# Normalisations and gates inverted as exponentials of logarithms, an unrolled linear attention, and paired steps in the softmax over heads

**Profiler page.** How to read it: one execution, slowest core, us unless ns; L and a number is a source line. 1 busy time by engine, 2 the same in 40 slices (tenths; PEclk the granted TensorE clock), 3 DMA queues, 4 the chain that set the end, 5 groups by cost and what they waited for, 6 DMA issues and landing times. The chain is left out here.

```text
span 2799.2 us, 36055 instructions
## 1 busy us (share of the span) xinstructions
PE 2478.7 (89%) x13989; PEld 949.5 (34%) x13989; DVE 1985.2 (71%) x1660; ACT 1554.3 (56%) x1906; POOL 1003.4 (36%) x496
## 2 busy tenths in 40 slices
PE   5999899999989977485999999999999999987696
PEld 3444444444444433232222222222222222224353
DVE  4545645455454614734999999999999999977767
ACT  1333343333334333135988898889988999842111
POOL 0676676767668660000222222222222222211111
PEclk7999999999999989777999999999999999998798
DMA  2010100001010010004011111111011110100000
GB/s 73 20 25 13 35 16 21 19 18 25 20 28 16 17 47 36 0 5 81 12 16 16 15 25 16 16 16 25 14 15 16 15 14 15 16 17 0 1 0 16
DMA packets 214161, 56.59 MB, mean 20 GB/s; under 512 B 196976, under 2 KB 208368, under 8 KB 213360
## 3 DMA queue, kind: packets, MB, share of 16 engines
q1 hardware_dynamic: 213136, 54.21, 9.8%
q10 hardware_dynamic: 864, 0.20, 0.0%
HBM read 29.06 MB, written 4.19 MB: 12 GB/s over the span
## 5 line engine op out<-in xcount | busy, mean ns | idle before, releaser
L855 POOL TENSOR_TENSOR hs_exps<-hs_exps,hs_r_total 128x2048 f32<-128x2048 f32 x64 | 291.8, 4559 | 937.3 <-ACT hs_r_total L1012 937.3
L511 ACT ACTIVATE aa_probs<-aa_slot 128x1024 f32<-128x1024 f32 (+1 forms) x320 | 286.5, 895 | 545.6 <-PE aa_slot L442 313.4
L539 POOL TENSOR_TENSOR aa_den<-aa_den,aa_probs 128x1024 f32<-128x1024 f32 (+3 forms) x264 | 526.3, 1994 | 138.9 <-ACT aa_probs L511 113.6
L994 ACT ACTIVATE hs_rounded<-hs_slot 128x1024 bf16<-128x1024 f32 x512 | 492.6, 1054 | 49.1 <-PE hs_slot L912 49.1
L1002 ACT ACTIVATE hs_exps<-hs_slot 128x1024 f32<-128x1024 f32 x512 | 474.1, 1040 | 4.2 <-PE hs_slot L912 3.8
L1065 DVE TENSOR_TENSOR hs_exps<-hs_exps,hs_total 128x2048 f32<-128x2048 f32 x192 | 427.7, 2283 | 64.4 <-ACT hs_total L1009 64.4
L912 PE MATMUL hs_slot<-l1a_q_stack,l1a_k_tile 48*128 48x512 bf16 x2048 | 358.4, 388 | 25.2 <-PEq L688 18.4
L603 DVE TENSOR_REDUCE aa_part_max<-aa_slot 128x2 f32<-128x1024 f32 (+3 forms) x288 | 298.1, 1085 | 100.6 <-PE aa_slot L419 100.4
L904 PE MATMUL hs_slot<-hs_maxima,net_w_neg_ident_bf 128*128 128x512 bf16 x1024 | 296.9, 384 | 36.3 <-DVE hs_maxima L1048 36.3
L455 PE MATMUL aa_acc_y<-aa_probs,aa_values 128*64 128x512 f32 (+3 forms) x1280 | 303.9, 553 | 0.0
L1056 DVE TENSOR_TENSOR hs_part_sums<-hs_exps 128x2048 f32<-128x2048 f32 x128 | 287.2, 2284 | 7.6 <-ACT hs_exps L1002 7.6
(11 more groups left out here) (204 smaller groups left out, 2918.0 us busy)
## 6 DMA issues: line engine op xcount, KB each, us to landing
aa_across_swapped<-aa_across SPq DMA_DIRECT2D x128, 128.0 KB, 2.3
l1a_k_tile<-part_scratch SPq DMA_DIRECT2D x756, 16.0 KB
l_w_ff_tw<-in_ff_tw SPq DMA_DIRECT2D x2, 2048.0 KB, 9.9
l1a_v_padded<-l1a_v_by_token SPq DMA_DIRECT2D x256, 16.0 KB, 2.0
part_scratch<-ph_parts SPq DMA_DIRECT2D x8, 384.0 KB, 3.7
l1a_q_stack<-part_scratch SPq DMA_DIRECT2D x48, 64.0 KB
trig_w_trig<-in_trig SPq DMA_DIRECT2D x1, 2048.0 KB, 8.2
aa_weights<-in_aa_pairs SPq DMA_DIRECT2D x8, 192.0 KB, 2.5
```

The lines of the kernel that those rows point to most:

```text
L511: nc.scalar.activation(probs_of(step[2:])[:, :, a:], sl[:, :, a:], ACT.Exp, scale=1.0 / 8.0).then_inc(act_read, 1)
L539: nc.gpsimd.tensor_tensor(dst, dst, src, ALU.add).then_inc(added, 1)
L855: nc.gpsimd.tensor_tensor(e, e, rtot[:, None, :].broadcast_to([P, 4, CW]), ALU.mult).then_inc(pool_scaled, 1)
L994: nc.scalar.activation(rounded[:, g % 2, places(j)], slot[:, no % SLOTS], ACT.Copy).then_inc(read, 1)
```

**Starting point.**

| What | us |
|---|---|
| median of three runs | 2813.86 |
| profiled execution, its own time | 2801.0 |
| its span in the trace | 2799.2 |
| TensorE busy in the span | 2478.7 (89%) |
| VectorE busy | 1985.2 (71%) |
| ScalarE busy | 1554.3 (56%) |
| GpSimd busy | 1003.4 (36%) |
| 1700 to 2100 us, all in the softmax over heads (22 groups): TensorE, VectorE, ScalarE busy | 388.6, 376.7, 360.3 |
| a normalisation late in the span | 2562.7 to 2575.3 |
| gated projections | 2575.6 to 2615.6 |
| linear attention | 2615.9 to 2761.4 |
| its 15 tiles between the turnings of the second and of the last key tile, 14 steps | 2635.02 to 2738.87, 7.4 each |

**Reference program.**

```python
def _layernorm(x):                     # before each block, and once more inside the gated one: nine in all
    m = mean(x); v = mean((x - m) ** 2)
    return (x - m) / sqrt(v + EPS)

# softmax over the 16 heads, for every pair of query and key
scores = einsum('bqnd,bknd->bnqk', q, k) / sqrt(8)
attn = softmax(scores, axis=1)
out = einsum('bnqk,bknd->bnqd', attn, v)

# gated linear attention, 16 heads of 8 features
gate_norm = sigmoid(linear(x, gate_w, gate_b)); gate_norm = gate_norm / (mean(gate_norm) + 1e-5)
q = elu(q * gate_norm) + 1; k = elu(k * gate_norm) + 1
out_num = q . cumsum(k v^T); out_den = q . cumsum(k) + 1e-5
out = out_num / out_den
```

**Patch.** A normalisation centres with one product (identity less 1/128), takes the variance of each token on all partitions, and inverts its root as exp(-0.5 ln(var + eps)) on ScalarE. In the softmax over heads TensorE fills two slots and then does eight heads' values by turns, the part sums are added down to four tiles instead of five in two steps, and GpSimd scales five heads instead of four. The gated projections invert the gate's mean by ln and exp on ScalarE, which also does the part below zero; GpSimd pads the values there. The linear attention is unrolled, its four score products run over 32 rows each, ScalarE spreads the queries and inverts the denominator of each tile by ln and exp, and the output projections are made inside the loop over tiles.

```diff
+                def centre(c):
+                    nc.tensor.matmul(cen[:, c], const["centre"][:], x[:, chunk(c)],
+                                     start=True, stop=True).then_inc(norm.centred, 1)
+                def variance(c):
+                    nc.tensor.matmul(var[:, c], const["mean"][:], sq[:, chunk(c)], start=True,
+                                     stop=True).then_inc(norm.var, 1)
+                centre(0)
+                centre(1)
+                for c in range(NC):
+                    if c + 2 < NC:
+                        centre(c + 2)
+                    variance(c)
...
+                nc.scalar.preload_act_table_set("natural_log_exp_and_others")
+
                 def square(c):
                     act.wait_ge(norm.centred, b + c + 1)
-                    nc.scalar.activation(sq[:, chunk(c)], cen[:, chunk(c)], ACT.Square).then_inc(norm.squared, 1)
+                    nc.scalar.activation(sq[:, chunk(c)], cen[:, c], ACT.Square).then_inc(norm.squared, 1)
                 def root(c):
                     act.wait_ge(norm.var, b + c + 1)
-                    nc.scalar.activation(std[:, c], var[:, c, 0:4], ACT.Sqrt, bias=const["eps"][:]).then_inc(norm.std, 1)
+                    nc.scalar.activation(log[:, chunk(c)], var[:, c], ACT.Ln, bias=const["eps"][:]).then_inc(norm.logged, 1)
+                    act.wait_ge(norm.logged, b + c + 1)
+                    nc.scalar.activation(rstd[:, chunk(c)], log[:, chunk(c)], ACT.Exp, scale=-0.5).then_inc(norm.rooted, 1)
                 square(0)
-                for c in range(1, NC):
-                    square(c)
-                    root(c - 1)
-                root(NC - 1)
+                square(1)
+                for c in range(NC):
+                    if c + 2 < NC:
+                        square(c + 2)
+                    root(c)
...
+                    dve.wait_ge(norm.rooted, b + c + 1)
+                    nc.vector.tensor_tensor(out[:, chunk(c)], cen[:, c], rstd[:, chunk(c)],
                                             ALU.mult).then_inc(norm.out, 1)
...
-        ADDS = 3
+        ADDS = 4
+        POOL_HEADS = 5
...
-                    e = ex[:, g % 2, 4 * POOL_QUAD:4 * POOL_QUAD + 4]
-                    nc.gpsimd.tensor_tensor(e, e, rtot[:, None, :].broadcast_to([P, 4, CW]),
...
-                    if r == POOL_QUAD:
+                    if r >= POOL_QUAD:
                         pe.wait_ge(pool_scaled, g + 1)
-                    else:
+                    if r != POOL_QUAD:
...
-                def sum_first(g):
-                    pe.wait_ge(added, ADDS * g + 2)
-                    if g:
+                def sum_half(g, half):
+                    pe.wait_ge(added, ADDS * g + 3 + half)
+                    if g and half == 0:
                         pe.wait_ge(copied, g)
                         pe.wait_ge(scaled, len(DVE_QUADS) * g)
-                    for i in (3, 7):
-                        nc.tensor.matmul(total[:], const["ident"][:], part[:, i], start=(i == 3), stop=False)
-                def sum_rest(g):
-                    pe.wait_ge(added, ADDS * g + 3)
-                    for i in range(3):
-                        last = nc.tensor.matmul(total[:], const["ident"][:], part[:, i], start=False, stop=(i == 2))
-                    last.then_inc(totalled, 1)
+                    for i in (2 * half, 2 * half + 1):
+                        last = nc.tensor.matmul(total[:], const["ident"][:], part[:, i], start=(i == 0), stop=(i == 3))
+                    if half:
+                        last.then_inc(totalled, 1)
                 for j in range(SL):
                     fill("R", 0, j)
...
                     if g + 1 < GROUPS:
                         for j in range(SL):
                             fill("E", g + 1, j)
-                    for j in range(HALF):
+                    for j in range(0, HALF, 2):
                         if g + 2 < GROUPS:
                             fill("R", g + 2, HALF + j)
+                            fill("R", g + 2, HALF + j + 1)
                         if g >= 0:
                             values(g, j)
+                            values(g, j + 1)
                     for j in range(HALF):
                         if g + 3 < GROUPS:
                             fill("R", g + 3, j)
-                        if j == 1 and g + 1 < GROUPS:
-                            sum_first(g + 1)
+                        if j == 2 and g + 1 < GROUPS:
+                            sum_half(g + 1, 0)
                     if g + 1 < GROUPS:
-                        sum_rest(g + 1)
+                        sum_half(g + 1, 1)
...
-                    nc.vector.tensor_tensor(part[:, 0:3], part[:, 0:3], part[:, 4:7], ALU.add).then_inc(added, 1)
+                    for i in (0, 2):
+                        nc.vector.tensor_tensor(part[:, i:i + 2], part[:, i:i + 2], part[:, i + 4:i + 6],
+                                                ALU.add).then_inc(added, 1)
 
                 def scale_heads(g):
                     dve.wait_ge(inverted, g + 1)
                     for r in DVE_QUADS:
-                        e = ex[:, g % 2, 4 * r:4 * r + 4]
-                        nc.vector.tensor_tensor(e, e, total[:, None, :].broadcast_to([P, 4, CW]),
+                        first = 4 * POOL_QUAD + POOL_HEADS if r > POOL_QUAD else 4 * r
+                        e = ex[:, g % 2, first:4 * r + 4]
+                        nc.vector.tensor_tensor(e, e, total[:, None, :].broadcast_to([P, 4 * r + 4 - first, CW]),
...
+                nc.scalar.preload_act_table_set("natural_log_exp_and_others")
+                for c in range(NC):
+                    act.wait_ge(mean_ps, c + 1)
+                    nc.scalar.activation(log_mean[:, chunk(c)], ps[:, c], ACT.Ln, bias=const["eps"][:]).then_inc(logged, 1)
+                    act.wait_ge(logged, c + 1)
+                    nc.scalar.activation(rsum[:, chunk(c)], log_mean[:, chunk(c)], ACT.Exp, scale=-1.0).then_inc(inverted, 1)
                 for i, (m, c) in enumerate(items):
+                    act.wait_ge(lin_done, i + 1)
+                    if i >= 2:
+                        act.wait_ge(ex_done, i - 1)
+                    nc.scalar.activation(low[:, m], lin[:, m, chunk(c)], ACT.Relu, scale=-1.0).then_inc(low_done, 1)
                     act.wait_ge(low_done, i + 1)
-                    nc.scalar.activation(ex[:, m, chunk(c)], low[:, m, chunk(c)], ACT.Exp).then_inc(ex_done, 1)
+                    nc.scalar.activation(ex[:, m, chunk(c)], low[:, m], ACT.Exp, scale=-1.0).then_inc(ex_done, 1)
...
-                    dve.wait_ge(mean_ps, c + 1)
-                    nc.vector.tensor_scalar(gsum[:, chunk(c)], ps[:, c], EPS, None, ALU.add).then_inc(mean_in, 1)
-                    dve.wait_ge(mean_in, c + 1)
-                    nc.vector.reciprocal(rsum[:, chunk(c)], gsum[:, chunk(c)]).then_inc(inverted, 1)
...
+                for c in range(NC):
+                    gained_by_norm(c)
+                for c in range(NC):
+                    normed_gate(c)
+                    linear(2 * c)
+                    linear(2 * c + 1)
+                    if c == 1:
+                        for g in range(4):
+                            values(g)
+                    if c >= 2:
+                        elu(2 * c - 4)
+                        elu(2 * c - 3)
+                for i in range(4, len(items)):
+                    elu(i)
...
+                def scores(t):
+                    if t % 4 == 0:
+                        pe.wait_ge(spread, t + 4)
+                    if t:
+                        pe.wait_ge(masked, 2 * t)
+                    for j in range(4):
+                        rows = slice(32 * j, 32 * j + 32)
+                        last = nc.tensor.matmul(qk[:, j], k[rows, tile(t)], q_spread[rows, t].rearrange("p r q -> p (r q)"),
+                                                start=True, stop=True, tile_position=(32 * j, 0))
+                    last.then_inc(qk_ps, 1)
...
+                def attend(t):
+                    b = t % 2
+                    pe.wait_ge(st_out, t + 1)
+                    if t >= 2:
+                        pe.wait_ge(scaled, t - 1)
+                    for m in range(2):
+                        nc.tensor.matmul(nd_ps[:, b, tile(m)], state[:, b, tile(m)], q[:, tile(t)],
+                                         start=(m == 0), stop=False, skip_group_check=True)
+                    pe.wait_ge(masked, 2 * t + 2)
+                    for m in range(2):
+                        for pos in range(HEADS):
+                            j = pos % 4
+                            h = pos // 4 + 4 * j
+                            lhs = v_pad[:, t, pos] if m == 0 else w["ones_pad"][:, pos]
+                            last = nc.tensor.matmul(nd_ps[32 * j:32 * j + 32, b, tile(m)], lhs, prod[:, b, h],
+                                                    start=False, stop=(pos >= 12), skip_group_check=True)
```

(153 more changed lines are left out.)

197 lines of the change are left out of this document (36 added, 161 removed).

**Outcome.** New time over old: 0.9528, so faster.

The changed kernel takes 2676.02 us (median of four runs, 2673.07 to 2679.05) against 2810.38 us before (2795.91 to 2817.29): a ratio of 0.9528, 95% interval 0.9488 to 0.9569. The forecast was 2710 us, 2665 to 2750, so the change gave 134 us where 104 were expected.

A forecast was written before the change was run, and what follows sets the result against it. Time was split into four places, with no engine alone bounding the softmax over heads, where a group is half a ring. Savings 16 + 53 + 13 + 22 = 104 us, so 2814 - 104 = 2710 us, range 2665 to 2750.

The forecast's parts named there:

- Linear attention, forecast 53 us: Linear attention: score products side by side save 38 us over 16 tiles, late reciprocals leaving the tail 15 us more.
- the new score products at 1.1 us: Linear attention: four score products of 32 rows each run side by side in about 1.1 us instead of 3.67.
- a tile at 5 us: Linear attention: a tile, repeating every 7.4 us before, was estimated at 5 us, saving 38 us over 16.
- late reciprocals: Linear attention's tail: four reciprocals of 3.35 us each leave it, saving 15 us.
- Gated projections, forecast 13 us: Gated projections: the gate's reciprocals, 3.35 us each on the path, become two ScalarE passes of about 0.63 us: 13 us.
- Softmax over heads, forecast 16 us: Softmax over heads: the ring loses 0.45 us, a group half of it, 0.25 us over 64 groups: 16 us saved.
- a ring of TensorE's work, the inversion and VectorE's work: Softmax over heads: no engine alone sets the end; a group of about 18.2 us is half of this ring.
- a wait for ScalarE: Softmax over heads: filling two slots at once waits for ScalarE to read the older slot, about 0.5 us a group.
- the longer last add on VectorE: Softmax over heads: VectorE gives up one head's scaling, 0.57 us, but splits its last add: a wash.
- Normalisations, forecast 22 us: Nine normalisations: each falls from 12.6 us to about 10.3 us, twelve ScalarE passes chaining behind the first product: 22 us.
- hardly anything for a low clock: Normalisations: only "a little more saved where the clock is low", without a size of its own.

**Why the prediction was right, and where it was too small.**

**The cause of the gain.** The linear attention gave most, 59.5 us (145.5 to 86.0). Its tile was paced by TensorE, whose four score products over 128 rows took 3.67 us of 7.4; over 32 rows each, side by side, they take 1.14. With these products alone put back to 128 rows (a stand-in for the time; its sums run over four heads), the kernel took 2715.4 us instead of 2676.0 and the stage 121.7 us instead of 86.0. The nine normalisations gave 37.5 us (140.0 to 102.5), the softmax over heads 19.7 (1208.0 to 1188.3) and the gated projections 13.7 (40.0 to 26.3).

The Trainium skill, "TensorE: Matmul & The Clock Gate", section "Measured speedup vs the span model", gives 3.07 times for four products of 32 rows and 512 columns side by side. The traces agree: 3.67 to 1.14 us is 3.2 times.

**Linear attention, forecast 53 us, measured 59.5.** The forecast had put the new score products at 1.1 us and a tile at 5 us, 2.4 us saved in each of 16 tiles. The first was right; a tile took 4.71 us on average, 4.23 where it neither turns keys nor projects, because the products, the masked values and the state follow one another on TensorE without a wait. From the first state product to the fifteenth the stage saved 37.9 us, where 14 tiles at 5 us would have given 34. The start of the stage, up to the first state product, took 13.1 us instead of 21.6, 8.5 less for the forecast's other two tiles. The other part, 15 us for late reciprocals that leave the tail, was right in kind and a little large: from the fifteenth state product to its end the stage lasted 20.0 us before and 6.9 after. The place behind the loop was most of the reciprocals' price, for with reciprocals of 0.95 us in each tile instead of exponentials the stage grew by only 5.4 us of the 15.2 that they take, and about 1.6 of those 5.4 are one stretch at 1.2 GHz.

**Gated projections, forecast 13 us, measured 13.7.** Four reciprocals of 3.35 us stood on VectorE's path, with TensorE idle for 13.8 us behind them; they are gone. No run isolated this stage; the agreement of term and trace is all that is shown.

**Softmax over heads, forecast 16 us, measured 19.7.** The forecast took a group for half of a ring of TensorE's work, the inversion and VectorE's work, so that half of any saving shows: half of 0.45 us over 64 groups. That is 14 us; the forecast rounded the half up to 0.25 and got 16. The half was tested from one side: VectorE given back one head to scale, 0.53 us a group, made a group 0.24 us longer (18.35 against 18.11) and the kernel 2693.7 us. The forecast also charged the pairs, two slots filled at once, with a wait for ScalarE; TensorE does wait 0.53 us there. Turned back to one slot and four heads by turns, with all the rest of the change kept, a group took 18.00 us and the kernel 2667.7 us. The pairs of the change's title bring nothing, then. Of the 0.31 us that a group saved (18.42 to 18.11), the fifth head on GpSimd is 0.24. The forecast had set that head off against the longer last add on VectorE, which did come out so (0.53 us less, 0.60 more). The sum with one product less, that longer add included, is left with about 0.12 to 0.18 us by subtraction; no run shows it alone.

**Normalisations, forecast 22 us, measured 37.5: the term that was mis-sized.** The forecast read one normalisation at 2.4 GHz (12.6 us), set 10.3 us against it and multiplied by nine, with hardly anything for a low clock. At 2.4 GHz it was nearly right, 12.7 to 10.0 us. But three of the nine had been 19.4 us long, TensorE busy 18.3 of them, in the two whose clock is wholly on record at a mean of 0.59 of full speed; they became 12.2, 12.8 and 12.6. The old form was a chain through TensorE, so at 1.2 GHz its products doubled on the path, and the clock fell back within it: in the one behind the channel attention it had risen to 2.4 GHz, and fell after sixteen records of one-column products, a pause of 0.40 us and one product of 512 columns, and stayed low to the end. The new one waits for TensorE only in its first half, and then is paced by ScalarE's passes of 0.6 to 0.7 us, which are as long at either clock. These three save 20.7 us, more than half of the 37.5. Which normalisations meet the low clock is in part chance: with the old ones put back into the changed kernel the first took 14.4 us and the seventh 18.1, where the kernel before had 19.4 and 12.7. The nine together came to 140 us both times, and the kernel took 2708.6 us; with the new form they came to 102 to 106 us in five traces, so 34 to 38 us is what the runs support.

**What the forecast left out.** The untouched stages became 5.8 us longer. Of these, 1.7 us are settled: TensorE idles for 3.26 us while ScalarE and VectorE finish a normalisation, where it had idled for 1.12, and the channel attention then begins at 1.2 instead of 2.4 GHz: 69.03 us instead of 67.34, and 67.34 again with the old normalisations. The Trainium skill, "TensorE: Matmul & The Clock Gate", section "What's actually happening", says that throttled is TensorE's default and that activity releases it; these rows agree. The rest of the 5.8 us is open: it is no more than what the first attention alone differs by from trace to trace (1003.3 to 1007.8 us).

**What to carry to other kernels.**

A small stage repeated nine times should be read in each of its places, not in one: where TensorE's clock was low, a chain through TensorE cost half as much again (19.4 us against 12.7), and moving its second half to ScalarE saved most just there. Where two engines hand work round in a ring, ask what share of a saving will appear (here 0.24 of 0.53 us, tried on VectorE's side), and test an order that only looks tidier, as the pairs here, for the wait that it adds. Products over 32 of 128 rows are worth placing side by side, once the trace shows that TensorE has no idle time in the loop.

**What the runs showed of the hardware that I had not expected.**

A reciprocal of 128 columns from the accumulators took 0.95 us, where a quarter of the 3.35 us for 512 columns would be 0.84. And a shorter stage can make its successor slower: after 3.26 us of idleness at its end the channel attention's first products ran at 1.2 GHz, in all five traces with the new normalisation, and after 1.12 us at 2.4 GHz, in both with the old.

The length of the pause does not settle it. Before the projections of the softmax over heads TensorE idled 3.71 us in each of the five. In three traces the clock fell to 1.2 GHz soon after the stage had begun, and the stage took 17.7 us; in two it stayed at 2.4 GHz, and the stage took 16.0. The code up to there is the same. These are the stage's first products in the changed kernel and in the one with the pairs undone:

```profile
1251.51 3.67 PE L671 MATMUL ph_acc<-net_normed,l1a_w_hs_w 128*128 128x512 f32 x8 [3.71 <-PEq L1738]
```

```profile
1247.61 5.37 PE L671 MATMUL ph_acc<-net_normed,l1a_w_hs_w 128*128 128x512 f32 x8 [3.71 <-PEq L1736]
```

So a trace of one execution can show a stage at either clock, and a saving read from one place of one trace may be the clock's.
